# Four terms of a group's sum on TensorE, with VectorE's per-group operations in a new order

**Profile.** One profiled execution on the slowest core, in us unless ns is written; L12 is line 12 of the kernel. 1 busy time (PEld: TensorE's weight loads), 2 busy tenths in 40 slices (PEclk: granted clock), 3 DMA queues, 4 the chain that ended last, 5 costly groups with the idle time before them and its releaser, 6 DMA issues. The chain is left out here.

```text
span 5448.1 us, 53653 instructions
## 1 busy us (share of the span) xinstructions
PE 2924.0 (54%) x12670; PEld 2007.7 (37%) x12670; DVE 3457.8 (63%) x7637; ACT 2664.4 (49%) x7036; POOL 3635.1 (67%) x3545
## 2 busy tenths in 40 slices
PE   1878768996999712224888555517665122220000
PEld 1545445654666512223566344415443111110000
DVE  5899878886777535544333355566777677774554
ACT  2788735443666424454555455565544455551000
POOL 1777577774777347775777677746774676636776
PEclk9788889897999756665555555555555555555555
DMA  1444312221233384432333355563443444432222
GB/s 57 136 137 139 109 46 67 72 66 56 96 100 96 120 294 97 106 93 78 106 104 102 91 129 129 127 221 105 124 122 110 121 146 137 138 126 68 73 75 71
DMA packets 589051, 597.81 MB, mean 110 GB/s; under 512 B 397982, under 2 KB 478269, under 8 KB 581584
## 3 DMA queue, kind: packets, MB, share of 16 engines
q1 hardware_dynamic: 475616, 490.61, 28.5%
q0 software_dynamic: 113136, 103.92, 9.4%
HBM read 270.84 MB, written 323.46 MB: 109 GB/s over the span
## 5 line engine op out<-in xcount | busy, mean ns | idle before, releaser
L844 PE MATMUL pa<-hj,hp 128*128 128x392 f32 x1568 | 565.7, 515 | 41.4 <-DVE hj L1083 41.4
L2471 POOL DMA_INDIRECT gx<-rows,meta x392 | 414.1, 1056 | 200.3 <-issue 110.6
L831 POOL DMA_INDIRECT gv<-tab_m,meta x392 | 434.1, 1107 | 161.5 <-issue 119.2
L1619 POOL DMA_INDIRECT gx<-rows,meta x392 | 418.4, 1067 | 168.4 <-issue 118.9
L1339 POOL DMA_INDIRECT xo<-x_rows,meta x392 | 399.3, 1019 | 194.6 <-issue 119.2
L530 POOL DMA_INDIRECT xg<-in_x_dram,meta x392 | 397.8, 1015 | 144.3 <-issue 107.7
L831 POOL DMA_INDIRECT gv<-tab_s,meta x392 | 413.1, 1054 | 119.7 <-issue 119.7
L2689 POOL DMA_INDIRECT gx<-rows,idx x392 | 390.8, 997 | 136.9 <-issue 123.8
L2216 POOL DMA_INDIRECT gx<-rows,meta x392 | 384.3, 980 | 139.5 <-issue 119.2
L1989 POOL DMA_INDIRECT gx<-rows,meta x392 | 375.1, 957 | 131.9 <-issue 119.3
L2482 PE MATMUL bnp<-hq,meta 128*1 128x128 f32 x784 | 172.8, 412 | 498.8 <-ACT hq L2530 498.8
(11 more groups left out here) (544 smaller groups left out, 8827.5 us busy)
## 6 DMA issues: line engine op xcount, KB each, us to landing
sums<-acc SPq DMA_DIRECT2D x49, 1024.0 KB, 4.0
rows<-o SPq DMA_DIRECT2D x168, 224.0 KB, 2.1
srow<-srcT_d SPq DMA_DIRECT2D x56, 448.0 KB, 4.4
erow<-encT_d SPq DMA_DIRECT2D x56, 448.0 KB, 5.4
rows<-o SPq DMA_DIRECT2D x56, 448.0 KB, 3.6
lx<-rows SPq DMA_DIRECT2D x112, 224.0 KB, 3.0
gx<-rows,meta POOLq DMA_INDIRECT x1568, 3.0
sums<-acc SPq DMA_DIRECT2D x112, 224.0 KB, 2.4
```

The source lines that it names most:

```text
L831: pool.indirect_dma_start(out=gv[:, j:j + 1], out_offset=None, in_=tab_m if first else tab_s, in_offset=bass.IndirectOffsetOnAxis(ap=meta[ ...
L844: last = nc.tensor.matmul(pa[:, 0:T], hp[:, g % 2, t, :], hj[:, g % 2, t, :], start=False, stop=False)
L1619: pool.indirect_dma_start(out=gx[:, g % NB, t, :], out_offset=None, in_=T3s, in_offset=bass.IndirectOffsetOnAxis(ap=meta[:, j, SROW:SROW + ...
L2471: pool.indirect_dma_start(out=gx[:, c % NB, t, :], out_offset=None, in_=T4, in_offset=bass.IndirectOffsetOnAxis(ap=meta[:, c * GW + t, SRO ...
```

**Timings so far.**

| what | value |
|---|---|
| time, median of 3 runs | 5449.81 us (5442.29 to 5454.69) |
| time of the profiled execution | 5449.97 us |
| its span | 5448.1 us |
| busy over the span: TensorE, VectorE, ScalarE, GpSimd | 54%, 63%, 49%, 67% |
| start of the first maximum pass (L2570), of the stage's last row (L2629) | 4259.6 us, 4916.78 us |
| 4260 to 4900 us (640 us), busy: TensorE, VectorE, ScalarE, GpSimd | 169.2, 496.6, 358.0, 396.8 us |
| 4260 to 4900 us: granted TensorE clock, busy share of the DMA engines | 0.56, 0.44 |
| 2590 to 2990 us (400 us): TensorE busy, granted clock | 355.1 us, 0.50 |
| gathers of the statistics stage: first starts, last starts | 4237.58 us, 4837.05 us |

**Computes.**

```python
deg = segment_sum(ones, dst); deg_safe = maximum(deg, 1.0)[:, None]
z = h[src] + h[dst] + ef
mean = segment_sum(z, dst) / deg_safe
mean_sq = segment_sum(z * z, dst) / deg_safe
std = sqrt(relu(mean_sq - mean * mean) + EPS_STD)
mx, mn = segment_max(z, dst), segment_min(z, dst)          # 0 where there is no edge
agg = concatenate([mean, mx, mn, std], axis=1)
amp = agg * (log(deg + 1) / AVG_D)
att = agg * (AVG_D / log(deg + 1))
hc = concatenate([h, agg, amp, att], axis=1).reshape(N, 13, d).mean(axis=1)
mu, var = hc.mean(axis=0), hc.var(axis=0)
out = (hc - mu) / sqrt(var + EPS_BN) * gamma + beta
```

**Change tried.** The sum of four terms (maximum, minimum, mean, three times `X`) goes from three VectorE operations to four TensorE matmuls of 512 columns into one of two PSUM banks, with the identity, minus the identity and three times the identity as weights. VectorE's `combined` becomes `variance`, which holds only the subtraction of the squared mean, and the order of a step becomes: arrival of group i, variance of group i - 2, running passes of group i - 1, finishing of group i - 2. ScalarE's order follows: the messages of group i, the deviation of group i - 2, the squares of the rows of group i - 3, the mean squares of group i - 1. TensorE does the four terms of group i and then the column sums of group i - 1.

```diff
@@ -2398,7 +2398,7 @@
             s_el = [own(f"pna_ef{k}") for k in range(NL)]
             s_so, s_ro = [own(f"pna_so{k}") for k in range(2)], [own(f"pna_ro{k}") for k in range(2)]
             s_tabs, s_z, s_msg, s_sum, s_m2, s_var, s_sd, s_res, s_hq, s_bn = (own(f"pna_{k}") for k in ("tabs", "z", "msg", "sum", "m2", "var", "sd", "res", "hq", "bn"))
-            s_mean = own("pna_mean")
+            s_mean, s_four, s_used = own("pna_mean"), own("pna_four_terms"), own("pna_terms_used")
             s_bc, s_bt, s_bs = own("pna_carry"), own("pna_carried"), own("pna_sums_in")
             s_rim = sem("pna_rim")
             W = 4 * D
@@ -2411,6 +2411,9 @@
                 m2 = sb("m2", [P, GW, D], F32, c1)
                 v = sb("v", [P, GW, D], F32, c1)
                 u = sb("u", [P, GW, D], F32, c1)
+                minus = sb("minus", [P, P], F32, c1)
+                three = sb("three", [P, P], F32, c1)
+                ups = ps("ups", [P, 2, 512], c1)
                 hq = sb("hq", [P, 2, GW, 2 * D], F32, c1)
                 a13 = sb("a13", [P, T], F32, c1)
                 ms = sb("ms", [P, GW, D], F32, c1)
@@ -2476,20 +2479,38 @@
                     def _(pe):
                         pe.wait_ge(s_tabs, 1)
                         nc.tensor.matmul(bnp[0:1, 0:2 * D], zc[:, :], ident[:, :], start=True, stop=False)
-                        for g in range(NW):
+
+                        def four_terms(g, a, xv, n):
+                            if g >= 2:
+                                pe.wait_ge(s_used, g - 1)
+                            o = ups[:, g % 2, 0:n * D]
+                            nc.tensor.matmul(o, three[:, :], xv, start=True, stop=False)
+                            for w, k in ((ident, 0), (ident, 2), (minus, 3)):
+                                last = nc.tensor.matmul(o, w[:, :], a[:, :, k * D:(k + 1) * D], start=False, stop=k == 3)
+                            last.then_inc(s_four, 1)
+
+                        for i in range(NW + 1):
+                            if i < NW:
+                                pe.wait_ge(s_sum, i + 1)
+                                four_terms(i, acc[:, i % 2, :, :], X[:, cols(i), :], GW)
+                            if i == NW - 1:
+                                pe.wait_ge(s_bc, 1)
+                                for q in range(2):
+                                    last = nc.tensor.transpose(cps[0:2 * D, q, 0:P], acc[:, (NW - 1) % 2, GW - 1, q * 2 * D:(q + 1) * 2 * D], ident[:, :])
+                                last.then_inc(s_bt, 1)
+                            if i == 0:
+                                continue
+                            g = i - 1
                             pe.wait_ge(s_hq, g + 1)
                             for t in range(GW):
                                 last = nc.tensor.matmul(bnp[0:1, 0:2 * D], meta[:, g * GW + t, MEND:MEND + 1], hq[:, g % 2, t, :], start=False, stop=False)
                             last.then_inc(s_bn, 1)
-                            if g == NW - 2:
-                                pe.wait_ge(s_bc, 1)
-                                for q in range(2):
-                                    last = nc.tensor.transpose(cps[0:2 * D, q, 0:P], acc[:, (NW - 1) % 2, GW - 1, q * 2 * D:(q + 1) * 2 * D], ident[:, :])
-                                last.then_inc(s_bt, 1)
                         pe.wait_ge(s_bc, 2)
                         for q in range(2):
                             last = nc.tensor.transpose(cps[:, q, 0:2 * D], ct[:, q, :], ident[:, :])
                         last.then_inc(s_bt, 1)
+                        pe.wait_ge(s_mean, 1)
+                        four_terms(NW, sB, XB[:, :, :], 1)
                         pe.wait_ge(s_hq, NW + 1)
                         nc.tensor.matmul(bnp[0:1, 0:2 * D], metaB[:, 0, MEND:MEND + 1], hq[:, NW % 2, 0, :], start=False, stop=False)
                         nc.tensor.matmul(bnp[0:1, 0:2 * D], zc[:, :], ident[:, :], start=False, stop=True).then_inc(s_bn, 1)
@@ -2530,13 +2551,15 @@
                             A.activation(hq[:, g % 2, 0:n, D:2 * D], hq[:, g % 2, 0:n, 0:D], ACT.Square).then_inc(s_hq, 1)
 
                         for i in range(NW + 2):
-                            if i >= 2:
-                                batch(i - 2, GW)
                             if i < NW:
                                 messages(i)
+                            if i >= 2:
+                                deviation(i - 2, GW)
+                            if i >= 3:
+                                batch(i - 3, GW)
                             if 0 <= i - 1 < NW:
                                 mean_squares(i - 1, acc[:, (i - 1) % 2, :, :], GW)
-                                deviation(i - 1, GW)
+                        batch(NW - 1, GW)
                         mean_squares(NW, sB[:, :, :], 1)
                         deviation(NW, 1)
                         batch(NW, 1)
@@ -2545,6 +2568,8 @@
                     def _(dve):
                         V = nc.vector
                         V.memset(zc[:, :], 0.0)
+                        V.tensor_scalar(minus[:, :], ident[:, :], -1.0, None, ALU.mult)
+                        V.tensor_scalar(three[:, :], ident[:, :], 3.0, None, ALU.mult)
                         V.memset(acc[:, 1, GW - 1, 0:2 * D], 0.0)
                         V.memset(acc[:, 1, GW - 1, 2 * D:4 * D], -BIG)
                         V.tensor_scalar(a13[:, :], meta[:, :, AMP], 1.0 / 13, None, ALU.mult)
@@ -2563,6 +2588,7 @@
                             dve.wait_ge(s_msg, g + 1)
                             if g >= 2:
                                 dve.wait_ge(s_so[g % 2], g // 2 * 16)
+                                dve.wait_ge(s_four, g - 1)
                             for t in range(GW):
                                 j = g * GW + t
                                 prev = acc[:, g % 2, t - 1, :] if t else acc[:, (g + 1) % 2, GW - 1, :]
@@ -2573,18 +2599,14 @@
                             last.then_inc(s_sum, 1)
                             dve.drain()
 
-                        def combined(g, a, xv, n):
-                            V.tensor_tensor(u[:, 0:n, :], a[:, :, 2 * D:3 * D], a[:, :, 3 * D:4 * D], ALU.subtract)
+                        def variance(g, n):
                             dve.wait_ge(s_m2, g + 1)
                             V.tensor_tensor(v[:, 0:n, :], ms[:, 0:n, :], m2[:, 0:n, :], ALU.subtract).then_inc(s_var, 1)
-                            dve.drain()
-                            V.scalar_tensor_tensor(u[:, 0:n, :], xv, 3.0, u[:, 0:n, :], ALU.mult, ALU.add)
-                            dve.drain()
-                            V.tensor_tensor(u[:, 0:n, :], u[:, 0:n, :], a[:, :, 0:D], ALU.add)
 
                         def finished(g, amp, xv, n):
+                            dve.wait_ge(s_four, g + 1)
                             dve.wait_ge(s_sd, g + 1)
-                            V.tensor_tensor(u[:, 0:n, :], u[:, 0:n, :], v[:, 0:n, :], ALU.add)
+                            V.tensor_tensor(u[:, 0:n, :], ups[:, g % 2, 0:n * D].rearrange("p (t d) -> p t d", d=D), v[:, 0:n, :], ALU.add).then_inc(s_used, 1)
                             if g >= 2:
                                 dve.wait_ge(s_ro[g % 2], g // 2 * 16)
                                 dve.wait_ge(s_bn, g - 1)
@@ -2597,12 +2619,13 @@
                             if i < NW:
                                 arrivals(i)
                             if i >= 2:
-                                finished(i - 2, a13[:, cols(i - 2)], X[:, cols(i - 2), :], GW)
+                                variance(i - 2, GW)
                             if 0 <= i - 1 < NW:
                                 sums(i - 1)
                                 if i - 1 == NW - 1:
                                     dve.sem_inc(s_bc, 1)
-                                combined(i - 1, acc[:, (i - 1) % 2, :, :], X[:, cols(i - 1), :], GW)
+                            if i >= 2:
+                                finished(i - 2, a13[:, cols(i - 2)], X[:, cols(i - 2), :], GW)
                             dve.drain()
 
                         V.memset(cr[:, 0, :], 0.0)
@@ -2622,7 +2645,7 @@
                         V.tensor_tensor(sB[:, 0, 2 * D:4 * D], sB[:, 0, 2 * D:4 * D], cps[:, 1, 0:2 * D], ALU.max)
                         dve.drain()
                         dve.sem_inc(s_mean, 1)
-                        combined(NW, sB, XB[:, :, :], 1)
+                        variance(NW, 1)
                         dve.drain()
                         finished(NW, aB[:, :], XB[:, :, :], 1)
                         dve.wait_ge(s_bn, NW + 1)
```

**Outcome.** New time over old: 0.9783, so faster.

| | before | after |
|---|---|---|
| median of 4 runs each, same chip | 5449.03 us (5442.29 to 5454.69) | 5330.06 us (5327.07 to 5334.49) |
| ratio, 95% interval | | 0.9783 (0.9766 to 0.98) |
| span of the profiled execution | 5448.1 us | 5329.3 us |
| first and last arrival operation of the statistics stage | 4248.8, 4879.7 us | 4254.2, 4768.1 us |
| 48 intervals, per group | 630.9 us, 13.14 us | 513.9 us, 10.71 us |

The kernel is 119 us faster. The spans differ by 118.8 us, and the stage's 48 intervals by 117.0 us; the first arrival comes 5.4 us later than before, and what follows the last one is 7.2 us shorter.

A forecast was written before the change was run, and what follows sets the result against it. VectorE was taken to set the statistics stage's pace at 13.2 us a group, with GpSimd and TensorE next at about 11.1 us; 48 intervals times 2.1 us save 101 us, the tail 1 or 2 us: 5350 us, between 5330 and 5392 us.

The forecast's parts named there:

- VectorE sets the pace before, and a good part of its group is a wait: Statistics stage before the change: VectorE sets the pace at 13.2 us a group, 1.8 us of it waiting for ScalarE's mean squares.
- Three operations and the wait go, and VectorE alone would need 9.3 us: Statistics stage: three whole-tile operations (2.1 us) leave VectorE and the 1.8 us wait is filled, leaving about 9.3 us a group.
- GpSimd needs 10.9 us and stops the gain: Statistics stage: eight gathers a group at 1057 ns each with 0.30 us gaps hold GpSimd at 10.9 us.
- TensorE's sum is 10.6 to 11.9 us, beside GpSimd's, so a group takes 11.1 us: Statistics stage: column sums of 3.57 us plus four terms of near 7 to 8.3 us; about 11.1 us a group expected.
- The case of a rising clock: Denser TensorE work raises its clock, leaving GpSimd as the bound, at about 5340 us; no separate chance given.
- The strongest way to slower, TensorE setting the pace at 13.6 us: Statistics stage: TensorE passes don't overlap, each taking 1138 ns; 13.6 us a group, about 5469 us; chance of slower 0.03.

**Why it came out so, and where the prediction was off.**

The main cause: VectorE's chain per group lost a wait of 1.8 us and three operations of 0.77 us (with their drains) and so fell below GpSimd's, and GpSimd's issuing of eight gathers, 10.7 us a group, took over the pace from VectorE's 13.1 us. The 48 intervals between the 49 groups fell from 630.9 to 513.9 us, 117 of the 118.8 us between the spans. That GpSimd holds the new pace was shown by taking one of its eight gathers away: 9.33 us a group, and a ratio of 0.966 instead of 0.9783. The gathers' transfers filled only 9.9% of the DMA engines' time.

- *VectorE sets the pace before, and a good part of its group is a wait.* Right. With the variance moved behind other work its wait for the mean squares fell from 89.1 us to 0.2 us over the stage.
- *Three operations and the wait go, and VectorE alone would need 9.3 us.* Right within half a microsecond: behind the start of the stage the measured kernel's VectorE works 10.7 - 1.6 = 9.1 us a group (1.6 us is the mean of its last 46 waits for gathered rows), and with seven gathers a group took 9.33 us.
- *GpSimd needs 10.9 us and stops the gain.* Right as a mechanism; the size was 10.7, because a gather took 1032 ns and not the 1057 ns of before. Its length isn't fixed: it depends on what VectorE is running when the gather starts (the last section).
- *TensorE's sum is 10.6 to 11.9 us, beside GpSimd's, so a group takes 11.1 us.* This is the step that failed. The eight instructions of four terms took (95.4 + 73.7 + 50.0)/49 = 4.5 us a group, not 7 to 8.3, and the column sums 148.9/49 = 3.0 us instead of 3.57: 7.5 us together. The prediction priced them at the stage's old clock of 0.56, and by passes of another stage at 0.50; with the four terms the stage was granted 0.81. In none of the 49 groups does the profile show an operation that waited for TensorE, the pace was GpSimd's alone, and 48 x 0.4 = 19 us are nearly all of the difference between the 5350 us forecast and the 5330.06 us measured. That this lies inside the range of 5330 to 5392 us, by 0.06 us, is luck. The case of a rising clock was named in the prediction and priced at 5340 us, 10 us too high for the 25 ns of each of 392 gathers.
- *The strongest way to slower, TensorE setting the pace at 13.6 us.* It didn't happen in the change as made. Slower is possible another way, though, by VectorE's waits. With the four terms moved to TensorE and the old order kept, the kernel took 5465.71 us, 0.5% slower than before: VectorE then waited some 1.9 us for the terms and 2.6 us for the mean squares in each group, and a group took 13.49 us. With the new order and the three operations left on VectorE it took 5357.5 us, 1.5% faster. So the new order is what makes the change pay; the four terms on TensorE are worth a further 0.7% only behind it, where 9 us of other work lie between the running passes and their use, and they aren't worth more because GpSimd's 10.71 us lies only 0.75 us under the 11.46 us a group that the order alone reaches.

The Trainium skill's page "FP8 and Floating Point Precision" (section "TensorE Precision Notes") says that true 32-bit matmuls take four passes through the array. By that, taken at one column a cycle, the four terms would stream for an estimated 4 x 4 x 512 / 2.4 GHz = 3.4 us at the higher clock. The trace comes close: a group at that clock had them between 4614.74 and 4618.44 us, 3.7 us.

**What to carry to other kernels.**

Taking operations off an engine gains only what doesn't come back as a wait: look at what ran beside the wait that you leave, and move work between a result and its use before you move work to another engine. Price the next bound from its own rows (here a count of gathers times the length and gap of one), since it caps what a further improvement can bring: behind the new order, 2.3 us less work on VectorE shortened a group by 0.75 us. Give TensorE's new work two prices, one for each clock level, when the change itself alters how busy TensorE is.

**What the runs showed of the hardware that was not expected.**

How long GpSimd takes to issue a gather depended on what VectorE was running when the gather started. GpSimd's lines in the timeline of the kernel after, 4603 to 4621 us:

```profile
4603.62 0.94 POOL L2474 DMA_INDIRECT gx<-rows,meta  x1 [0.30 <-issue]
4604.87 0.94 POOL L2474 DMA_INDIRECT gx<-rows,meta  x1 [0.31 <-issue]
4606.12 0.95 POOL L2474 DMA_INDIRECT gx<-rows,meta  x1 [0.30 <-issue]
4607.37 1.37 POOL L2474 DMA_INDIRECT gx<-rows,meta  x1 [0.30 <-issue]
4609.05 0.94 POOL L2474 DMA_INDIRECT gx<-rows,meta  x1 [0.30 <-issue]
...
4614.30 0.94 POOL L2474 DMA_INDIRECT gx<-rows,meta  x1 [0.31 <-issue]
...
4618.04 1.45 POOL L2474 DMA_INDIRECT gx<-rows,meta  x1 [0.30 <-issue]
```

The gather at 4606.12 started beside an idle VectorE and took 0.95 us. Those of 1.37 and 1.45 us started while the arrival, which reads two inputs in SBUF, was running (4607.23 to 4607.92 and 4617.98 to 4618.67 us), and each ended 0.82 us after it. The gather at 4603.62 started in the middle of the addition `u<-ups,v` (4603.35 to 4604.04 us), one of whose inputs lies in PSUM, and took 0.94 us; the one at 4604.87 started 0.04 us before a whole-tile operation and took 0.94 us beside it.

This holds through the steady part of the stage in the five kernels. Of 1228 gathers that started while an operation with two SBUF inputs was running, 1225 took, within 0.02 us, the rest of that operation plus 0.82 us, and no less than 0.94 us. All 71 that started beside `u<-ups,v` took 0.94 or 0.95 us; in the kernel with the new order alone, where the same addition has both inputs in SBUF, the gathers that started beside it took 1.22 to 1.23 us. So it is not VectorE's load as such that counts: the mean over the stage was 1057 ns before, 1032 after, 1111 with the new order alone, and 1023 with seven gathers, where VectorE hardly idled either. In the change as made, relieving VectorE also relieved GpSimd.

The Trainium skill's page "SBUF — State Buffer" (section "Who interferes with whom") says that a VectorE instruction with two SBUF inputs contends with a GpSimd instruction that reads SBUF. The trace agrees: the gathers, which take their row numbers from `meta` in SBUF, ended 0.82 us after such an operation and were not stretched by the addition that reads one input from PSUM.

TensorE's clock in this stage differed with its work: granted 0.56 of full speed before, 0.57 with the new order alone, 0.81 after, and 0.75 between 4300 and 4700 us with the four terms in the old order, where they followed 5.84 us of idling and began at 1.2 GHz. In another stage of the kernel after (2590 to 2990 us), with TensorE busy for 349.7 of 400 us, 0.50 was granted.
